# The FFN stage as a static three-tile pipeline, with the residual added by an accumulating DMA

## The edit

All of `pass_ffn` is rewritten. The loops become one static program over 16 tiles, in which step t works on tiles t+1 and t+2 (quantise, transpose), t (gate, up), t-1 (down) and t-2 (layer norm). TensorE's five groups of eight transposes stand between the groups of matmuls, and use the two PSUM buffers in turn (`x_place`, `i_place` number them). ScalarE takes `MAGIC` off again with a second activation, where VectorE did. GpSimd multiplies the SiLU by the up weights' scale, and VectorE's own multiply of gate by up is folded into the scaling of up. The down product goes straight into `res`, and a DMA issued by GpSimd adds `h2` to it in SBUF; for the last tile VectorE adds it, from a load into `xs`. The gate, up and down weights are issued with the first smoothing operations between them. The functions not shown (`load`, `smooth`, `gate_up`, `down`, `copy_x`, `silu`, `scales`, `scale_gate`, `scale_inter`, `normalise`) hold the operations they held before, on static indices. `copied` counts the copies of both kinds of transposes, `turned` the transposes.

```diff
-        qi = sb("qi", [P, FF], BF16)
...
-        part = sb("part", [P, 2, 512])
...
+        x_place, i_place, at = {}, {}, 0
+        for t in range(-1, TILES + 1):
+            if is_tile(t + 1):
+                x_place[t + 1, 0] = at
+                at += 1
+            if is_tile(t - 1):
+                i_place[t - 1] = at
+                at += 1
+            if is_tile(t + 1):
+                for b in range(1, 4):
+                    x_place[t + 1, b] = at
+                    at += 1

...
+            for t in range(TILES):
+                if t == LAST - 1:
+                    sp.wait_ge(q_ready, 2 * TILES)
+                    sp.dma_start(xs[:, 0, :], h2[LAST * P:, :]).then_inc(last_in, 16)
+                if t < LAST:
+                    store(t)
+            sp.wait_ge(out_ready, TILES)
+            sp.dma_start(out[LAST * P:, :], res[:, LAST % 2, :]).then_inc(stored[LAST % 2], 16)
             for r in range(2):
                 sp.wait_ge(stored[r], PAIRS * 16)

...
         @block.gpsimd
...
+            def weigh_gate(t):
+                if is_tile(t):
+                    if t == 0:
+                        pool.wait_ge(consts_in, 64)
+                    pool.wait_ge(silu_ready, t + 1)
+                    nc.gpsimd.tensor_tensor(gate[:], gate[:], ws[:, 1, :], ALU.mult).then_inc(gate_ready, 1)
+
+            def smooth_inter(t):
+                if is_tile(t):
+                    pool.wait_ge(inter_ready, t + 1)
+                    nc.gpsimd.tensor_tensor(up[:], inter[:], inv_i[:], ALU.mult).then_inc(xi_ready, 1)
+
+            def add_residual(t):
+                if is_tile(t) and t < LAST:
+                    pool.wait_ge(down_scaled, (t + 1) * DOWN)
+                    nc.gpsimd.dma_start(res[:, t % 2, :], h2[t * P:(t + 1) * P, :], accum_op=ALU.add) \
+                        .then_inc(added[t % 2], 16)
+
+            load(0)
+            load(1)
+            nc.gpsimd.dma_start(w_in_up[0][:], w_gate.rearrange("(c p) f -> p c f", p=P)).then_inc(w_in[0], 16)
             identity(nc, pool, ident[:], ident_zero, ident_ready)
+            smooth(0, 0)
+            nc.gpsimd.dma_start(w_in_up[1][:], w_up.rearrange("(c p) f -> p c f", p=P)).then_inc(w_in[1], 16)
+            smooth(0, 1)
+            nc.gpsimd.dma_start(wd[:], w_down.rearrange("(c p) d -> p c d", p=P)).then_inc(w_in[2], 16)
+            load(2)
+            for t in range(-1, TILES + 2):
+                add_residual(t - 2)
+                smooth(t + 2, 0)
+                smooth(t + 2, 1)
+                load(t + 4)
+                weigh_gate(t)
+                smooth_inter(t)

...
         @block.tensor
...
+            def turn_x(t, b):
+                if is_tile(t):
+                    place = x_place[t, b]
+                    i = b // 2
+                    pe.wait_ge(q_ready, 2 * t + i + 1)
+                    wait(pe, copied, place - 1)
+                    for c in range(8):
+                        k = 8 * (b % 2) + c
+                        last = nc.tensor.transpose(tp[place % 2][:, c, :], q[:, i, k * P:(k + 1) * P], ident[:])
+                    last.then_inc(turned, 1)
+
+            def turn_inter(t):
+                if is_tile(t):
+                    place = i_place[t]
+                    pe.wait_ge(qi_ready, t + 1)
+                    wait(pe, copied, place - 1)
+                    for k in range(KF):
+                        last = nc.tensor.transpose(tp[place % 2][:, k, :], inter[:, k * P:(k + 1) * P], ident[:])
+                    last.then_inc(turned, 1)
+
...
+            for t in range(-1, TILES + 1):
+                gate_up(t, 0, 0)
+                gate_up(t, 0, 1)
+                turn_x(t + 1, 0)
+                gate_up(t, 1, 0)
+                turn_inter(t - 1)
+                gate_up(t, 1, 1)
+                turn_x(t + 1, 1)
+                down(t - 1, 0)
+                turn_x(t + 1, 2)
+                down(t - 1, 1)
+                turn_x(t + 1, 3)
+                down(t - 1, 2)
+                down(t - 1, 3)

         @block.scalar
+            def quantise(t, i):
+                if is_tile(t):
+                    act.wait_ge(rscale_ready, 2 * t + i + 1)
                     nc.scalar.activation(xs[:, i, :], xs[:, i, :], ACT.Copy, bias=MAGIC,
                                          scale=rscale[:, i:i + 1]).then_inc(shifted, 1)
+                    wait(act, turned, x_place[t - 1, 2 * i + 1] + 1 if t else 0)
+                    act.wait_ge(shifted, 2 * t + i + 1)
+                    nc.scalar.activation(q[:, i, :], xs[:, i, :], ACT.Copy, bias=-MAGIC).then_inc(q_ready, 1)
+
...
+            quantise(0, 0)
+            for t in range(-1, TILES + 2):
+                quantise(t + 1, 1)
+                copy_x(t + 1, 0)
+                silu(t)
+                copy_inter(t - 1)
+                root(t - 2)
+                copy_x(t + 1, 1)
+                quantise(t + 2, 0)
+                copy_x(t + 1, 2)
+                copy_x(t + 1, 3)
+                shift_inter(t)

         @block.vector
...
+            def make_inter(t):
+                if is_tile(t):
+                    dve.wait_ge(gu_done, 2 * t + 2)
+                    dve.wait_ge(gate_ready, t + 1)
+                    wait(dve, qi_ready, t)
+                    nc.vector.scalar_tensor_tensor(out=up[:], in0=gu_ps[1][:], scalar=scale[:, t % 2, 1:2],
+                                                   in1=gate[:], op0=ALU.mult, op1=ALU.mult).then_inc(up_scaled, 1)
+                    dve.wait_ge(up_scaled, t + 1)
+                    wait(dve, turned, i_place[t - 1] + 1 if t else 0)
+                    nc.vector.tensor_scalar(inter[:], up[:], 10.0, -10.0, ALU.min, ALU.max).then_inc(inter_ready, 1)
+
+            def round_inter(t):
+                if is_tile(t):
+                    dve.wait_ge(i_shifted, t + 1)
+                    nc.vector.tensor_scalar(inter[:], up[:], MAGIC, None, ALU.subtract).then_inc(qi_ready, 1)
+
+            def take_down(t, n):
+                if is_tile(t):
+                    if n == 0:
+                        wait(dve, stored[t % 2], t // 2 * 16)
+                    dve.wait_ge(down_done, t * DOWN + n + 1)
+                    chunk = res[:, t % 2, n * 512:(n + 1) * 512]
+                    nc.vector.scalar_tensor_tensor(out=chunk, in0=down_ps[n % 2][:], scalar=scale[:, t % 2, 2:3],
                                                    in1=ws_d[:, n * 512:(n + 1) * 512],
                                                    op0=ALU.mult, op1=ALU.mult).then_inc(down_scaled, 1)
+                    if t == LAST:
+                        if n == 0:
+                            dve.wait_ge(last_in, 16)
+                        dve.wait_ge(down_scaled, t * DOWN + n + 1)
+                        nc.vector.tensor_tensor(chunk, chunk, xs[:, 0, n * 512:(n + 1) * 512], ALU.add) \
+                            .then_inc(last_sum, 1)
+                        dve.wait_ge(last_sum, n + 1)
+                        statistics(t, n)
+
+            def statistics(t, n):
+                sn.done(nc.vector.bn_stats(out=stats[:, n, :], in_=res[:, t % 2, n * 512:(n + 1) * 512]))
+
+            def variance(t):
+                if is_tile(t):
+                    if t < LAST:
+                        dve.wait_ge(added[t % 2], t // 2 * 16 + 16)
+                        for n in range(4):
+                            statistics(t, n)
+                    sn.settle()
+                    sn.done(nc.vector.bn_aggr(out=mv[:], in_=stats[:]))
+                    sn.settle()
+                    nc.vector.tensor_scalar(var[:], mv[:, 1:2], LN_EPS, None, ALU.add).then_inc(var_ready, 1)
+
...
+            scales(0, 0)
+            for t in range(-1, TILES + 2):
+                take_down(t - 2, 3)
+                round_inter(t - 1)
+                scales(t + 1, 1)
+                scale_gate(t)
+                variance(t - 2)
+                scales(t + 2, 0)
+                normalise(t - 2)
+                make_inter(t)
+                take_down(t - 1, 0)
+                take_down(t - 1, 1)
+                scale_inter(t)
+                take_down(t - 1, 2)
```

More of the change, by code:

```diff
@@ L2376, in pass_ffn @@
     DOWN = D // 512
+    LAST = TILES - 1
     with ExitStack() as ctx:
@@ L2414, in pass_ffn @@
         w_in = [sem(f"f_w_{name}_in") for name in ("gate", "up", "down")]
-        inv_in, consts_in = sem("f_inv_in"), sem("f_consts_in")
+        inv_in, consts_in = [sem(f"f_inv_in{i}") for i in range(2)], sem("f_consts_in")
         ident_zero, ident_ready = sem("f_ident_zero"), sem("f_ident_ready")
         xb_in = [sem(f"f_xb_in{r}") for r in range(2)]
-        res_in = [sem(f"f_res_in{r}") for r in range(2)]
+        last_in = sem("f_last_in")
         xs_ready = sem("f_xs_ready")
         scale_steps, rscale_ready = sem("f_scale_steps"), sem("f_rscale_ready")
[L2421 to L2424, removed]
+        shifted, q_ready = sem("f_shifted"), sem("f_q_ready")
```

(193 more changed lines are left out.)

83 lines of the change are left out of this document (7 added, 76 removed).

## The program it belongs to

```python
def _dynamic_quant(x, inv_smooth):
    xs = x.astype(jnp.float32) * inv_smooth
    scale = jnp.maximum(jnp.max(jnp.abs(xs), axis=-1, keepdims=True) / QMAX, 1e-08)
    q = jnp.clip(jnp.round(xs / scale), -QMAX, QMAX)
    return (q, scale)

def _quant_gemm(q, x_scale, w_q, w_scale):
    acc = q @ w_q.T
    return acc * x_scale * w_scale[None, :]

x_flat = x.reshape(-1, H).astype(jnp.bfloat16)
qg, sg = _dynamic_quant(x_flat, inv_gate)
qu, su = _dynamic_quant(x_flat, inv_up)
gate_out = _quant_gemm(qg, sg, w_gate, s_wgate)
up_out = _quant_gemm(qu, su, w_up, s_wup)
inter = jax.nn.silu(gate_out) * up_out
inter = jnp.clip(inter, -SWIGLU_LIMIT, SWIGLU_LIMIT).astype(jnp.bfloat16)
qi, si = _dynamic_quant(inter, inv_inter)
out = _quant_gemm(qi, si, w_down, s_wdown)
...
x = _layernorm(x + _L0_ffn_ref(x, ...), axis=-1)
```

## Baseline

| | before |
|---|---|
| median of 3 runs | 3152.23 us |
| lowest, highest | 3151.87 us, 10728.87 us |
| the profiled execution's own time | 3143.11 us |
| its span | 3141.5 us |
| mean granted TensorE clock | 0.892 |
| busy: PE, DVE, ACT, POOL (share of the span) | 79%, 54%, 34%, 31% |

### Its profile

One profiled execution on the slowest core, in us unless ns is written; L12 is line 12 of the kernel. 1 busy time (PEld: TensorE's weight loads), 2 busy tenths in 40 slices (PEclk: granted clock), 3 DMA queues, 4 the chain that ended last, 5 costly groups with the idle time before them and its releaser, 6 DMA issues. The chain is left out here.

```text
span 3141.5 us, 38297 instructions
## 1 busy us (share of the span) xinstructions
PE 2483.3 (79%) x13568; PEld 1385.9 (44%) x13568; DVE 1691.2 (54%) x2793; ACT 1081.5 (34%) x1780; POOL 961.0 (31%) x656
## 2 busy tenths in 40 slices
PE   6999958888799997566758999999996036777775
PEld 4666635655444443344543444444443013333332
DVE  2555533333455553777750024454455827898986
ACT  1222224434144443356560023233233213443432
POOL 7565200000154554543530011122122424223320
PEclk9999979999899999777868999999998558888888
DMA  4333332121212112243416012212212393222212
GB/s 187 137 123 143 108 131 76 69 90 60 88 36 63 43 43 74 95 136 134 138 69 244 0 41 81 107 41 80 81 54 78 118 248 72 67 93 67 73 60 81
DMA packets 101453, 292.70 MB, mean 93 GB/s; under 512 B 13729, under 2 KB 47009, under 8 KB 78414
## 3 DMA queue, kind: packets, MB, share of 16 engines
q1 hardware_dynamic: 91294, 261.71, 23.2%
q0 software_dynamic: 10032, 29.36, 4.5%
HBM read 219.38 MB, written 92.64 MB: 99 GB/s over the span
## 5 line engine op out<-in xcount | busy, mean ns | idle before, releaser
L1712 POOL TENSOR_TENSOR e_drive<-e_od,e_coef 128x1536 f32<-128x1536 f32 x16 | 69.9, 4368 | 688.1 <-DVE e_coef L1693 688.1
L2309 DVE TENSOR_TENSOR e_mt<-e_up_ps,e_silu 128x512 f32<-128x512 f32 x64 | 44.3, 692 | 420.7 <-PE e_up_ps L2216 330.7
L2229 PE MATMUL e_out_ps<-e_wo,e_mt 128*128 128x512 f32 x512 | 263.2, 596 | 0.0
L2208 PE MATMUL e_gate_ps<-e_y,e_wg 128*128 (+1 forms) x512 | 234.7, 602 | 21.1 <-DMA e_wu<-in_mlp_up 20.9
L2561 PE MATMUL f_down_ps<-f_wd,f_qit 128*128 128x512 bf16 x512 | 143.8, 448 | 121.2 <-ACT f_qit L2603 84.2
L2216 PE MATMUL e_up_ps<-e_y,e_wu 128*128 (+1 forms) x512 | 230.3, 592 | 1.3 <-DVE e_mt L2309 1.3
L1480 ACT ACTIVATE c_p<-c_s_ps 128x1024 f32<-128x1024 f32 (+1 forms) x160 | 150.2, 939 | 231.5 <-PE c_s_ps L1434 229.5
L1369 POOL TENSOR_TENSOR c_pair<-c_p 128x1024 f32<-128x1024 f32 (+1 forms) x80 | 153.7, 1922 | 157.8 <-ACT c_p L1480 138.7
L2263 ACT ACTIVATE e_silu<-e_gate_ps 128x512 f32<-128x512 f32 x64 | 38.2, 597 | 435.4 <-PE e_gate_ps L2208 435.1
L376 PE MATMUL a_fw<-a_xt,a_dft 128*128 128x256 f32 x768 | 172.5, 386 | 13.3 <-ACT a_sq L447 12.6
L1508 DVE CUSTOM_DVE_ANT_0 c_junk<-c_row_ps,c_mask 128x128 bf16<-128x128 f32 (+3 forms) x256 | 115.0, 488 | 117.0 <-PE c_row_ps L1406 116.7
(11 more groups left out here) (255 smaller groups left out, 5155.2 us busy)
## 6 DMA issues: line engine op xcount, KB each, us to landing
a_xf<-in_x_twice SPq DMA_DIRECT2D x16, 1024.0 KB, 6.1
a_xl<-in_x_twice SPq DMA_DIRECT2D x16, 1024.0 KB, 8.4
h<-a_xn SPq DMA_DIRECT2D x16, 1024.0 KB, 10.9
b_x<-h SPq DMA_DIRECT2D x16, 1024.0 KB, 6.8
d_hs<-h SPq DMA_DIRECT2D x16, 1024.0 KB, 6.5
hs<-d_hs SPq DMA_DIRECT2D x16, 1024.0 KB, 7.6
e_hs<-hs SPq DMA_DIRECT2D x16, 1024.0 KB, 4.8
e_res<-h SPq DMA_DIRECT2D x16, 1024.0 KB, 4.8
```

What stands on the lines that cost most here:

```text
L2208: last = nc.tensor.matmul(gate_ps[:], wg[:, c, m * P:(m + 1) * P], y_slot(g)[:, 0, c, :], start=(c == 0), stop=(c == HC - 1))
L2229: nc.tensor.matmul(out_ps[r][:], lhs, wo[:, m, 0:H], start=(m == 0), stop=(m == MC - 1))
```

## Measured

The edit saved 4.9% of the run time.

The kernel takes 2997.8 us (median of 4 runs, 2995.72 to 3003.36) against 3152.05 us: a ratio of 0.9511, interval 0.9498 to 0.9523. The profiled execution took 3003.36 us, its span is 3001.6 us.

What follows compares the result with a forecast made beforehand. VectorE was taken to set the last pass's pace; relieved of work, a tile takes TensorE's 24.5 us plus 2 us allowed, 26.5 us, 8.8 less. Over 15 tiles that is 132 us: 3152 - 132 = 3020 us, range 2985 to 3080.

Steps and rivals of the forecast that it cites:

- the main mechanism: Last pass: VectorE sets the pace, busy 31.5 of 35.3 us a tile; adds, rounding and multiply leave it, 18.7 us remain.
- the steady tile: Each tile of the last pass: 26.5 us, 8.8 less than now, 132 us over 15 tiles.
- the start: Beginning of the last pass: still waits for the same weights, so nothing taken off.
- The engines' new busy times: Per tile: VectorE 18.7 us, ScalarE about 17.5, GpSimd about 13.5, none above TensorE.
- The 24.5: TensorE's work in a tile, put at 24.5 us, down from 26.2 busy with some matmuls at the lower clock.
- The allowance of 2 us: Added to each tile for VectorE's wait for the accumulating DMA and its SBUF operations meeting GpSimd.
- the end: The drain after the last tiles: as long as before, nothing taken off.
- The order of the transposes: TensorE's list: with transposes between the matmuls it idles less; no separate size given.
- The way to the other side: Accumulating DMA slow, some 20 us inside VectorE's list: tile about 36 us, 3163 us, no gain; no chance of its own.

## Afterwards

### Why the prediction was right, and where it missed

The forecast was 3020 us with a range of 2985 to 3080, and the measured time is 2997.8 us, from 3152 us. The direction and the main mechanism held. One term of the sum, the steady tile, was mis-sized; another, the start, was put at nothing and cost time, so the two errors have opposite signs. That the total missed by only 22 us is in part luck: the 13 steady tiles gave 44 us more than forecast, and the rest of the pass 22 us less.

**Main cause.** VectorE set the pace of the kernel before: it was busy for 125 of 140 us. Most of its waste was the four residual adds with two SBUF operands. In the steady tiles one of the four began while GpSimd smoothed the next rows and stood still until both smoothing operations were done: 7.81 us where it needs 0.69. With only these adds left out of the kernel before, it took 3030.6 us, 121 of the 154 us gained. With GpSimd's smoothing cut to 64 columns and the adds kept, the kernel before took 3047.6 us, and the mean of an add fell from 2258 to 795 ns. That is 5.8 of the adds' 9.0 us a tile, so most of their cost was blocking. Put back into the kernel after in place of the accumulating DMA, the adds cost 84 us (3082.2 us). The Trainium skill, "SBUF — State Buffer", section "Who interferes with whom", has the rule: a VectorE instruction with two SBUF inputs contends with a GpSimd instruction that reads SBUF. These traces agree: 0.69 us alone, 3.61 and 7.81 us beside GpSimd, and 0.75 us, unslowed, for the scaling that reads PSUM and one SBUF operand.

**The engines' new busy times, close.** The prediction took the adds, the rounding and one multiply off VectorE and left it 18.7 us a tile, ScalarE 17.5 and GpSimd 13.5. In the steady stretch of the kernel after, at 23.0 us a tile, VectorE has 17.8 (108.24 of 140 us), ScalarE 17.5 and GpSimd 14.3. None of them stands above TensorE, as the prediction said.

**The steady tile, mis-sized.** The prediction gave TensorE 24.5 us of work and 2 us a tile for VectorE's waits: 26.5 us, where the kernel before has 35.3. Measured: 23.0 us, TensorE busy without a gap at a granted clock of 1.00. The 24.5 was shaded down from the 26.2 us busy in the trace of before, too little. In that trace, where the granted clock was 0.88 on the mean, the down matmuls after 9 us of idling took 317 ns each at a granted clock of 0.70, and 221 at 1.00. The allowance of 2 us came to nothing, since VectorE's waits (1.1 us for the DMA) lie in slack that TensorE never sees. The 13 steady tiles gave 158 us where the forecast's 8.8 us a tile would have given 114.

**The start, missed.** The prediction took nothing on or off for the start, because it waits for the same weights, and counted the first two tiles like the steady ones. But in the kernel after, the rows of tile 2 are needed early in two lists, and they wait in the queue behind three weight loads. In GpSimd's list a multiply that tile 0 needs stands behind the smoothing of these rows. In ScalarE's list copies that tile 1 needs stand behind their rounding. From the gate matmuls of tile 1 to those of tile 2 it took 51.3 us instead of 35.5. With the load of those rows issued ahead of the down weights, and nothing else changed, the kernel took 2981.1 us: some 17 us were lost to the place of one line. Moving the multiply or the copies instead was not tried; the two chains ended within a quarter of a microsecond of each other, so moving one alone should not help. The time to the gate matmuls of tile 1 fell by 6.8 us and the end by 4.3 us, which the forecast left out as well.

**The order of the transposes.** The prediction said of it only that TensorE would idle less. With the operations where the change put them, TensorE's list in the old order and ScalarE's fitted to it, the kernel took 3123.8 us (32.0 us a tile); most of that was a shift in ScalarE's list that stood behind late copies, for with the shift moved ahead it took 3059.3 us (26.7 us a tile). So the old order of TensorE costs 3.7 us a tile with the lists as they then stand. Of the 12.2 us that a steady tile lost, relief from the adds gives 9.1 alone (35.2 to 26.1 us). The last 3.1 need the interleaved order: in the old one, with all the other moves made, a tile took 26.7 us and not less than 26.1. The rounding and the multiply that left VectorE were not moved alone, so what they give in the new order is open.

**The way to the other side, not met.** The prediction named a slow accumulating DMA, 20 us a tile. It landed 7.9 us after issue (the plain load of the kernel before: 4.8 us), and VectorE waited about 1 us for it.

### What to carry to other kernels

When an engine on the path shows an operation with a mean far above its length elsewhere, look at what GpSimd runs in those moments: a form with one PSUM operand, or a DMA that adds, can take the work out of its way. The lists of the engines tie each other, so when one is reordered, ask of each operation in the others what it now stands behind; one shift behind late copies cost 65 us here. In a pipeline made deeper, order the first loads by the first need in every engine's list: small rows ahead of weights that are needed later.

### What the runs showed of the hardware

- How long a blocked add stands still beside two GpSimd operations that follow each other at once was not always the same. In the kernel before, 12 adds that began during the first of two smoothing operations lasted 7.8 to 8.5 us, through both. One, at 3046.96 us, got in between: it lasted 3.61 us, and the two smoothing operations took 9.05 us together where they otherwise took about 8.15. In the kernel after with the adds put back on VectorE, an add that began beside the multiply of inter got in ahead of the smoothing that followed at once (2.00 us), and that smoothing took 4.54 us instead of 4.10. What decides between the two is open. The Trainium skill ("SBUF — State Buffer", "Summary: rules for kernel authors") says that of two such instructions the second to issue blocks until the first finishes; the add that got in between agrees, but in 12 cases here it was the time of two instructions, and the measurement decides.
- VectorE's normalising operation, with one large SBUF tensor in and one out, is held as well: 1.35 us alone, 1.64 to 2.00 us beside GpSimd's multiply in the kernel after, and 3.68 us in the kernel with TensorE's old order and the shift moved ahead, where it is recorded as begun 0.23 us before that multiply.

The add that got in between, in the timeline of before:

```profile
3045.48 9.05 POOL L2494 TENSOR_TENSOR f_xs<-f_xb,f_inv 128x2048 f32<-128x2048 bf16 x2
...
3046.96 3.61 DVE L2705 TENSOR_TENSOR f_res<-f_res,f_part 128x512 f32<-128x512 f32 x1
```
